# A decoder layer whose sequence loops are written out, with constants for every count and address

### Which function is being tuned?

```python
x = x + _L0_attn_ref(_layernorm(x), ...)              # 16 heads, causal
x = x + _L0_xattn_ref(_layernorm(x), ctx, ctx, ...)   # softmax(q k^T) v, one head of 256
h = layernorm(x, ln1_scale, ln1_shift)
x = x + attention(h, wq, wk, wv, wo, bo)              # 16 heads, causal
h = layernorm(x, ln2_scale, ln2_shift)
topk_scores, topk_idx = top_k(h @ gate_w, 2)          # two of eight experts
out_e = (silu(h @ w1[e]) * (h @ w2[e])) @ w3[e]
x = x + sum(out_e * softmax(topk_scores))
```

### Which lines change?

`each_body` emits all ten bodies in Python; `c` is an integer everywhere. The order of the work, the instructions on data, the buffers and the waits are the same. The experts' loop has a function of its own and is left as it was, as is the small loop with which SyncE loads the later context tiles in cross attention.

```diff
 def each_body(eng, emit):
 
-    emit(-1, PRO, 1)
-    emit(0, FIRST, 0)
-    with eng.Fori(0, (NSEQ - 2) // 2) as i:
-        for k in range(2):
-            emit(i * 2 + (1 + k), MID, (1 + k) % 2)
-    emit(NSEQ - 1, LAST, 1)
-    emit(NSEQ, DRAIN, 0)
+    for c in range(-1, NSEQ + 1):
+        emit(c, {-1: PRO, 0: FIRST, NSEQ - 1: LAST, NSEQ: DRAIN}.get(c, MID), c % 2)
```

### What does the profiler show before the change?

The page is one execution under the profiler, slowest core; times in us unless marked ns, Lnnn a source line. Parts: engine busy times, 40 slices in busy tenths (PEclk is TensorE's granted clock), DMA queues, the critical chain, the costliest instruction groups (busy, mean ns, idle before and its releaser), DMA issues. The chain is left out here.

```text
span 1730.2 us, 33763 instructions
## 1 busy us (share of the span) xinstructions
PE 1477.5 (85%) x9810; PEld 1022.7 (59%) x9811; DVE 989.9 (57%) x2255; ACT 793.7 (46%) x1598; POOL 631.4 (36%) x647
## 2 busy tenths in 40 slices
PE   2899999999769999589999999994443999999993
PEld 2455555555458888444556545643442888888883
DVE  3777766777257676487777777764663333333221
ACT  1366655656434444136556555563332444444441
POOL 4353444543111110445354535422762323322221
PEclk9799999999989999779999999997556999999997
DMA  5532233322020000233233323312553232332334
GB/s 130 153 99 88 86 99 98 101 85 84 12 60 25 12 12 1 81 110 90 91 105 96 102 75 104 106 52 71 191 186 98 46 55 49 53 49 50 49 49 115
DMA packets 165127, 139.17 MB, mean 80 GB/s; under 512 B 46624, under 2 KB 158624, under 8 KB 164896
## 3 DMA queue, kind: packets, MB, share of 16 engines
q1 hardware_dynamic: 151728, 119.97, 24.0%
q0 software_dynamic: 13296, 17.77, 5.5%
HBM read 88.69 MB, written 53.16 MB: 82 GB/s over the span
## 5 line engine op out<-in xcount | busy, mean ns | idle before, releaser
L624 DVE TENSOR_REDUCE ffn_maxes<-ffn_row 128x1 f32<-128x384 f32 (+3 forms) x352 | 214.1, 637 | 98.2 <-PE ffn_row L389 96.8
L624 DVE TENSOR_REDUCE self_maxes<-self_row 128x1 f32<-128x384 f32 (+3 forms) x352 | 213.2, 636 | 92.7 <-PE self_row L389 89.5
L521 ACT ACTIVATE ffn_probs<-ffn_key 128x512 f32<-128x512 f32 (+1 forms) x352 | 186.6, 558 | 117.6 <-PE ffn_key L401 114.0
L521 ACT ACTIVATE self_probs<-self_key 128x512 f32<-128x512 f32 (+1 forms) x352 | 186.6, 558 | 99.3 <-PE self_key L401 95.6
L1510 POOL DMA_INDIRECT result_rows<-x_sb,expert_meta x71 | 110.5, 1556 | 284.3 <-DVE x_sb L1605 258.6
L386 PE MATMUL ffn_row<-ffn_k_rows,ffn_q_rows 96*128 96x384 bf16 (+3 forms) x512 | 135.5, 319 | 31.0 <-DVE ffn_maxes L624 22.1
L386 PE MATMUL self_row<-self_k_rows,self_q_rows 96*128 96x384 bf16 (+3 forms) x512 | 132.5, 312 | 20.7 <-DVE self_maxes L624 10.5
L699 POOL TENSOR_SCALAR_AFFINE_SELECT ffn_probs<-ffn_probs 128x512 f32<-128x512 f32 x128 | 81.9, 645 | 164.6 <-ACT ffn_probs L521 164.5
L699 POOL TENSOR_SCALAR_AFFINE_SELECT self_probs<-self_probs 128x512 f32<-128x512 f32 x128 | 80.6, 635 | 163.8 <-ACT self_probs L521 163.8
L1573 ACT ACTIVATE x_sb<-expert_ht 128x512 f32<-128x512 f32 x71 | 42.5, 598 | 202.8 <-PE expert_ht L1536 202.8
L1562 PE MATMUL expert_out<-y_sb,x_sb 128*128 x568 | 134.2, 379 | 0.8 <-ACT x_sb L1573 0.8
(11 more groups left out here) (325 smaller groups left out, 3544.5 us busy)
## 6 DMA issues: line engine op xcount, KB each, us to landing
self_q_rows<-self_parts SPq DMA_DIRECT2D x192, 64.0 KB, 2.3
self_k_rows<-self_parts SPq DMA_DIRECT2D x192, 64.0 KB, 2.2
ffn_q_rows<-ffn_parts SPq DMA_DIRECT2D x192, 64.0 KB, 2.3
ffn_k_rows<-ffn_parts SPq DMA_DIRECT2D x192, 64.0 KB, 2.3
x_sb<-sorted_rows SPq DMA_DIRECT2D x71, 128.0 KB, 2.1
x_sb<-in_L_ffn_w_dram SPq DMA_DIRECT2D x32, 256.0 KB, 3.3
self_parts<-self_parts_q SPq DMA_DIRECT2D x16, 384.0 KB, 2.6
self_parts<-self_parts_k SPq DMA_DIRECT2D x16, 384.0 KB, 2.6
```

The lines of the kernel that those rows point to most:

```text
L521: act.activation(probs[g % 2][:, at:at + len(heads) * n], key_ps[(u + g) % 2][:, 0:len(heads) * n], ACT.Exp, scale=DK ** -0.5).then_inc(ex ...
L624: dve.tensor_reduce(maxes[g % 2][:, heads[0]:heads[-1] + 1, qt], row_ps[step % ROW_BANKS][:, 0:len(heads) * n].rearrange("p (h n) -> p h n ...
```

### How fast was the old version?

| what | value |
| --- | --- |
| time, median of 3 (lowest to highest) | 1732.19 us (1732.13 to 1738.64) |
| the profiled execution: its own time; its span | 1731.97 us; 1730.2 us |
| instructions in the profile | 33763 |
| PE busy | 1477.5 us (85%) |
| DVE busy | 989.9 us (57%) |
| ACT busy | 793.7 us (46%) |
| POOL busy | 631.4 us (36%) |
| q8 instruction queue | 71 packets, 1.16 MB, 0.3% of 16 engines |
| q14 instruction queue | 32 packets, 0.26 MB, 0.1% |

### Faster or slower?

Change in run time: +0.41%.

The written-out kernel takes 1741.55 us (median of 20 runs, 1737.06 to 1745.53) against 1734.55 us of the kernel before (20 runs beside it). The ratio is 1.0041 with a 95% interval of 1.0032 to 1.005: slower by 7 us, outside the range given.

What follows compares the result with a forecast made beforehand. TensorE was taken to set the pace where the change acts, routing's scatters and short VectorE steps in routing. Loop returns, 2 x 1.1 us plus perhaps 1 to 2 us, gave 4 us off 1732.2: 1728 us, range 1717 to 1737.

Steps and rivals of the forecast that it cites:

- the one that put the registers at nothing: Routing's steps, 3.83 us with constants, 3.77 from registers: register arithmetic is hidden under the data work, some ten waits long.
- The loop's return: Returns to the loop's head: removing them saves 1.1 us each in self-attention and the second attention.
- The 1 to 2 us of cross attention and routing: Cross attention and routing: perhaps 1 to 2 us more saved, from loop returns that could not be seen.
- The gain through the row maxima: TensorE's 22.1 us wait for row maxima: a third, 7 us, saved if VectorE reached its reductions sooner; VectorE's equal times oppose.
- The slow clock: Granted clock falls to 0.93 around TensorE's waits for row maxima; it would shrink together with those waits.
- The rival for slower: 18 written-out attention sequences: TensorE waits for instructions, 1.1 us each, adding 20 us, 1752 us; slower by over 0.5%: 0.15.
- the 0.5% that had a chance of 0.58: Whole kernel: time stays within 0.5% of the one before, chance 0.58; faster 0.27, slower 0.15.

### Why was the prediction wrong?

**The main cause.** Forecast was 1728 us, between 1717 and 1737; measured were 1741.55. With constants, GpSimd's large multiply in the layer norm of the second attention starts 0.18 us after its subtraction, where register work had made it 0.25. VectorE's third small step on the variance comes 0.25 us after the same moment. In the six looped sequences it used to start together with the multiply and take 0.17 us; now the multiply starts 0.07 us ahead of it and it is held until the multiply ends, 1.85 us, in seven of eight sequences. VectorE feeds TensorE its row maxima there, so TensorE's wait for them grew from 22.1 to 31.3 us. Written out, but with that multiply delayed to 0.41 us after the subtraction, the kernel took 1723.43 us and that wait was 19.3; with GpSimd's queue in that phase alone written out and all else looped, 1747.55 against 1733.38 us of the kernel before.

The Trainium skill, "SBUF — State Buffer", section "Who interferes with whom", states this rule: VectorE and GpSimd share a pair of ports, a `tensor_scalar` in a two-port mode or an instruction with two inputs in SBUF may need it, and "Whoever issues first gets the shared pair for the whole instruction". The trace agrees: the held steps end within 0.03 us of GpSimd's operation (853.16 and 853.13), and where GpSimd's multiply starts 0.07 us ahead VectorE's step is held in every sequence, where VectorE starts 0.16 us or more ahead in none. That the ports are what is shared is the page's statement, and no run shows in which mode the small step runs; the runs show the holding and the order.

**The step that failed** is the one that put the registers at nothing, since they are hidden under the data work. For VectorE's chain in routing that was right: 3.83 us with constants and 3.77 from registers, and about the same after. It was then carried over to all engines and phases. GpSimd's register work was not hidden: it opened its gap from 0.18 to 0.25 us, and the kernel gained by it. The trace of the kernel before held the evidence: its sequence 1 was normalized by code with constants already, and there the gap was 0.18 us and VectorE's step took 1.85 us, the one long execution of eight:

```profile
745.42 1.85 DVE L656 TENSOR_SCALAR ffn_var_eps<-ffn_var_eps 128x4 f32<-128x4 f32 x1
```

```profile
745.35 1.89 POOL L712 TENSOR_TENSOR y_sb<-ffn_hn,ffn_rstd 128x1024 f32<-128x1024 f32 x1 [0.18 <-POOL ffn_hn L707]
```

**The loop's return** was right in its sign and too small. Forecast were 1.1 us for each attention, from two returns to the loop's head in each, and 1 to 2 us more from cross attention and routing. In self-attention, from one sequence's first `max_parts` cast to the next one's, those behind a return took 52.9 us against 52.15 for the others, and 52.1 throughout when written out: about 0.8 us for each of two returns. In the second attention, from third step to third step, they took 57.6 and 57.8 against 55.0, about 2.7 for each. That is 2 x 0.8 + 2 x 2.7 = 7.0 us, not 2.2. The 2.7 is not a fixed price: with GpSimd's queue in that phase written out and the others looped, the same two took 58.3 and 58.7 against 57.2 and 57.3, so 1.0 to 1.5 for each. With GpSimd in the second attention left in its loop and all else written out, the kernel took 1725.17 us, 8.2 less than the one before, and the sequences behind GpSimd's own returns took 54.9 and 55.1: its return alone shows no cost.

The 1 to 2 us of cross attention and routing did not come: cross attention, from its first to its last row maximum, went from 183.7 to 183.1 us, routing, from its first to its last copy of the logits, from 96.7 to 97.8.

Part of the return had hidden in another row: before, TensorE's idle time of 0.94 us from 890.95 stands as a wait for row maxima, but VectorE had finished its latest one at 890.93:

```profile
891.89 0.40 PE L386 MATMUL ffn_row<-ffn_k_rows,ffn_q_rows 96*128 96x128 bf16 x4 [0.94 <-DVE ffn_maxes L624]
```

```profile
890.25 0.68 DVE L624 TENSOR_REDUCE ffn_maxes<-ffn_row 128x1 f32<-128x512 f32 x1
```

What makes up the rest of the 2.7 us is open. The Trainium skill, "Runtime: NRT & Kernel Launch", section "Instruction fetch mechanics", says that a taken branch out of the instructions at hand forces a fetch before execution goes on; the cost at returns agrees with it, but no run here separates the fetch from the other work of a return.

**The gain through the row maxima** was priced at 7 us, a third of the 22.1 us that TensorE waits for them, and set aside since VectorE runs alike in both forms. The lever was the right one, with the sign turned: the same wait rose by 9.2 us, through another engine. The slow clock went with it, as the forecast had said: against the written-out kernel with the multiply delayed, the second attention has 12.0 us more of this wait (31.3 and 19.3) and 3.4 us more of TensorE's busy time for the same products (390.8 and 387.4), at a granted clock of 0.95 against 0.96.

**The rival for slower**, TensorE waiting for longer straight code (20 us more), is wrong: the 2.2 us in which TensorE's score products waited for nothing but their issue are gone after, and with all of TensorE's straight code kept and only GpSimd's multiply delayed the kernel was faster than the one before (1723.43 against 1733.38 us).

**The size.** The change of 0.41% lies within the 0.5% that had a chance of 0.58, but that is luck: it is not a small effect but what is left of two larger ones, of opposite signs.

**The sum.** In the profiled executions the span grew by 11.4 us, where the medians differ by 7. The second attention has 8.9 of it (410.2 to 419.1): some 5.5 to 6.2 gained, as that phase takes 404.0 to 404.7 where the race is not lost or only once, and 14.4 to 15.1 lost to it. Self-attention gave 1.8 back. The passage from self-attention to cross attention took 5.0 more, in code that has constants in both kernels. Its closing 16 products took 5.98 us instead of 3.69: from 468 to 472 us the granted clock was 0.50, the lower of the two levels (1.2 GHz), and before it was 1.00, though TensorE had been busy for much the same part of the 12 us ahead (8.0 us, before 8.3). Whether this part belongs to the change is open. With the multiply delayed the same products took 6.38 us, also at 0.50; with GpSimd's one queue looped, and so the same code for self-attention, they took 3.69, as they did with that queue alone written out. So it came in two of three profiles of written-out self-attention and in none of two of the looped one. It does not explain why the change is slower, as the fastest kernel, the delayed one, has it too. Beyond the second attention the medians of the kernels move by a few us more or less than that phase does (14.2 against 10.5 when that queue alone is written out). Part of this is the experts' loop, whose code is the same in all: from its first to its last transpose it took between 361.5 and 367.2 us in the five profiles; why wasn't traced.

### What carries over to other kernels?

Removing instructions from an engine that is not the bottleneck can still cost time when that engine then starts a long operation a few hundredths of a microsecond ahead of a short one on an engine that feeds the one setting the pace. Here three added instructions on GpSimd, which did nothing but delay its multiply by 0.23 us, made the written-out kernel faster. Before such a change, look through the trace for small operations whose longest execution is ten times their median, see what GpSimd was doing then, and check which of the two forms of the code those executions belong to. Where two queues are released by the same event, fix their order on purpose rather than leave it to a few hundredths of a microsecond.

### What was not expected of the hardware?

- The two starts repeat to a few thousandths of a microsecond, sequence by sequence. In all six looped sequences of the kernel before, the trace has GpSimd's multiply 0.001 to 0.002 us ahead of VectorE's step, and VectorE went through; written out, it has it 0.069 to 0.073 ahead in all seven sequences, and VectorE was held.
- The border is narrow. At the second stall, the subtraction into `ffn_max_parts`, the written-out kernel and the one with that queue alone written out have twelve such pairs: VectorE went through in four, where GpSimd's start stands 0 to 0.006 us ahead, and was held in eight, where it stands 0.005 to 0.016 us ahead.
- Where both started at 846.09, VectorE went through in 0.17 us and GpSimd's multiply took 1.92 us instead of 1.89: yielding costs GpSimd 0.03 us, and VectorE 1.68.
- VectorE's maxima, which read PSUM, are not held: in the written-out kernel with the multiply delayed, two of them in a row took 1.28 us from 848.51, as elsewhere, while GpSimd's multiply ran from 848.60 to 850.49.
